# Weight loading by expert in a two-layer mixture-of-experts and attention kernel

**Profiler page.** One profiled execution on the slowest core, in us unless ns is written; L12 is line 12 of the kernel. 1 busy time (PEld: TensorE's weight loads), 2 busy tenths in 40 slices (PEclk: granted clock), 3 DMA queues, 4 the chain that ended last, 5 costly groups with the idle time before them and its releaser, 6 DMA issues.

```text
span 1441.7 us, 30310 instructions
## 1 busy us (share of the span) xinstructions
PE 1234.3 (86%) x8740; PEld 996.6 (69%) x8741; DVE 882.2 (61%) x2258; ACT 744.1 (52%) x1895; POOL 699.4 (49%) x599
## 2 busy tenths in 40 slices
PE   5449999999459999989999999999978059999997
PEld 4238888888346767767676776767666048888887
DVE  6564444444438777777878777787765644444443
ACT  4853333333246667666666666666653443333332
POOL 7215666776214343434434353443443026777775
PEclk9769999999679999999999999999999569999999
DMA  7755666665472606143160614316005954444444
GB/s 246 221 154 119 143 145 145 144 146 114 107 176 54 150 1 155 36 106 83 44 146 0 162 27 101 88 44 131 1 1 201 397 145 74 75 75 74 73 74 59
DMA packets 99973, 159.88 MB, mean 111 GB/s; under 512 B 17808, under 2 KB 61584, under 8 KB 97872
## 3 DMA queue, kind: packets, MB, share of 16 engines
q1 hardware_dynamic: 55024, 110.67, 27.1%
q0 software_dynamic: 27264, 37.82, 16.5%
q10 hardware_dynamic: 17632, 10.75, 2.5%
HBM read 80.55 MB, written 78.66 MB: 110 GB/s over the span
## 4 chain that ended last, share of the span: by engine, by line
PE 64%; DVE 12%; ACT 9%; issue 7%; DMA 5%; SPq 1%; POOL 1%; POOLq 0%; ACTq 0%; DVEq 0%
PE psum L75 15%; PE psum L77 13%; PE psum L76 13%; PE psum L1492 7%; ACT p_rows L1296 5%; DVE negmax L1387 5%; PE psum L1504 4%; PE psum L842 4%; PE psum L1431 3%; PE psum L836 2%; DMA moe_xf<-xt_xf_hot 2%; PE psum L1439 2%; DVE p_rows L1320 1%; DVE xt_xf_hot L701 1%; ACT xt_xf_hot L439 1%
## 5 line engine op out<-in xcount | busy, mean ns | idle before, releaser
L1320 POOL TENSOR_SCALAR p_rows<-p_rows,factor 128x128 f32<-128x128 f32 (+3 forms) x256 | 273.4, 1086 | 413.2 <-DVE factor L1396 413.2
L1296 ACT ACTIVATE p_rows<-psum,negmax 128x512 f32<-128x512 f32 (+3 forms) x512 | 263.3, 534 | 126.0 <-DVE negmax L1387 126.0
L866 ACT ACTIVATE h<-psum 128x512 f32<-128x512 f32 x142 | 84.8, 597 | 326.2 <-PE psum L77 326.2
L1387 DVE TENSOR_REDUCE negmax<-psum 128x1 f32<-128x512 f32 (+3 forms) x512 | 209.4, 481 | 50.9 <-PE psum L1439 50.9
L892 DVE TENSOR_TENSOR xt_lo<-psum,xt_hi 128x256 fp32r<-128x256 f32 x142 | 60.3, 425 | 254.0 <-ACT xt_hi L870 250.5
L535 POOL DMA_INDIRECT xg<-moe_xf,ids x142 | 140.2, 987 | 150.0 <-DVE ids L707 93.8
L1492 PE MATMUL psum<-ident,p_rows 128*128 128x128 f32 x1280 | 165.7, 278 | 25.9 <-ACT p_rows L1296 22.8
L1492 PEld LDWEIGHTS psum<-ident,p_rows 128*128 128x128 f32 x1280 | 146.9, 143 | 42.7 <-ACT p_rows L1296 22.4
L75 PE MATMUL psum<-w_hi,ht_lo 128*128 x568 | 171.1, 301 | 0.5 <-issue 0.2
L76 PE MATMUL psum<-w_lo,ht_hi 128*128 x568 | 158.6, 279 | 0.0
L77 PE MATMUL psum<-w_hi,ht_hi 128*128 x568 | 158.5, 279 | 0.0
(11 more groups left out here) (184 smaller groups left out, 2652.8 us busy)
## 6 DMA issues: line engine op xcount, KB each, us to landing
q_rows<-q_rows_d SPq DMA_DIRECT2D x64, 192.0 KB, 5.4
k_rows<-k_rows_d SPq DMA_DIRECT2D x64, 192.0 KB, 6.0
q_rows_d<-xn_or_qk SPq DMA_DIRECT2D x45, 256.0 KB
kept_w_hi<-w_hi SPq DMA_DIRECT2D x16, 512.0 KB
kept_w_lo<-w_lo SPq DMA_DIRECT2D x16, 512.0 KB
w_hi<-kept_w_hi SPq DMA_DIRECT2D x8, 1024.0 KB, 20.6
w_lo<-kept_w_lo SPq DMA_DIRECT2D x8, 1024.0 KB, 22.9
k_rows_d<-qk_hi SPq DMA_DIRECT2D x30, 256.0 KB
```

Of the source, the lines that this page charges most:

```text
L866: act.activation(m.h[p][:], hb[p][:], ACT.Gelu).then_inc(self.gelu_done, 1)
L1296: last = act.activation(m.rows_of(h)[:, IN_ROWS[i]:IN_ROWS[i] + (i + 1) * P], s[:, AT_QUERY[i]:AT_QUERY[i] + (i + 1) * P], ACT.Exp, bias=m ...
L1320: last = eng.tensor_scalar(m.rows_of(h)[:, cut], m.rows_of(h)[:, cut], m.factor[h % 2][:, i:i + 1], None, ALU.mult)
L1387: dve.tensor_reduce(m.negmax[:, i, h % GH:h % GH + 1], s[:, AT_QUERY[i]:AT_QUERY[i] + (i + 1) * P], AX.X, ALU.max, negate=True).then_inc(s ...
```

**Old kernel.**

| what | before |
|---|---|
| time, median of 3 | 1444.5 us (1443.39 to 1446.55) |
| the profiled execution's own time | 1443.46 us |
| its span in the profile | 1441.7 us |
| TensorE matmul busy | 1234.3 us (86%) |
| VectorE busy | 882.2 us (61%) |
| ScalarE busy | 744.1 us (52%) |
| GpSimd busy | 699.4 us (49%) |
| granted TensorE clock, mean | 0.943 |
| chain that ended last, by engine | PE 64%, DVE 12%, ACT 9%, issue 7%, DMA 5% |

**Computes.**

```python
def ffn(x, ln_gamma, ln_beta, gate_w, w1, w2):        # E = 8 experts, K = 2, C = 256, F = 512
    rn = (xf - mu) * rsqrt(var + EPS) * ln_gamma + ln_beta
    probs = softmax(rn @ gate_w.T)
    rw, sel = top_k(probs, 2)
    comb = sum(one_hot(sel, E) * rw[..., None], axis=1)
    h = gelu(einsum('nc,efc->enf', xf, w1), approximate=False)
    y = einsum('enf,ecf->enc', h, w2)
    return einsum('enc,ne->nc', y, comb)

x = x + 0.5 * ffn(layernorm(x), ...)
x = x + attention(layernorm(x), ...)
x = x + 0.5 * ffn(layernorm(x), ...)
```

**Change tried.** The first layer waits for x before it loads weights, and loads and splits the chunks expert by expert (w1 and w2 of expert 0, then 1, and so on). Four chunks (experts 0 and 1) are split ahead of the tiles, all with TensorE and ScalarE; the other twelve are split in the tile loop, one for each of the first tiles, by ScalarE and VectorE. GpSimd splits none. Two splits instead of four stand before the ranks. The first 16 bodies of the tile loop are written out, and the first 14 tiles each wait for their own expert's weights, by a value made in the routing. The parts are stored in 16 pieces of 1 MB from tile 16 on. The second layer loads experts 0 and 1 first, and the other experts after its normalised groups are stored and x is copied to the sums. The small matmuls for the gate's constants move behind the scores, and the constants that the turning needs are made first.

```diff
+SPLIT_FIRST = 4
+GATED = 14
+WRITTEN_OUT = 16
@@ class Core
     def vector(self, dve):
+        dve.wait_ge(self.const, self.CLEARED)
+        dve.wait_ge(self.small, 48)
+        for k in range(KC):
+            dve.tensor_scalar(self.gw_gamma[:, k, 0:E], self.gw[:, k, :], self.gamma[:, k:k + 1], None, ALU.mult)\
+               .then_inc(self.beta_ready, 1)
+
+    def vector_rest(self, dve):
         dve.wait_ge(self.const, self.CONSTS)
...
@@ class Moe
-    BY_POOL = 9
-    EARLY = (2, 3, 4, 5)
-    AHEAD = 3
-    BEFORE_RANKS = 4
-    PARTS = 4 * E
+    BEFORE_RANKS = 2
+    KEPT = 2 * E
+    HELD_BACK = 2
@@ def sync
-        self.load_weights(sp)
-        sp.wait_ge(self.comb_stored, 32)
...
+        if self.from_kept:
+            for e in range(self.HELD_BACK):
+                self.load_expert(sp, e)
+            for g in range(GROUPS):
+                sp.wait_ge(self.xf_stored[g % len(self.xf)], 16 * (g // len(self.xf) + 1))
+            store_sums()
+            for e in range(self.HELD_BACK, E + 2):
+                sp.wait_ge(self.kept_in[e % 2], 64 * (e // 2))
+                sp.sem_inc(self.expert_in, 1)
+                if e < E:
+                    self.load_expert(sp, e)
+        else:
+            sp.wait_ge(c.x_rows[c.QUARTERS - 1], 16)
+            for n in range(STAGED):
+                self.load_chunk(sp, n)
+            for n in range(STAGED, SPLIT_FIRST + STAGED):
+                sp.wait_ge(self.lo_in_psum, n - STAGED + 1)
+                self.load_chunk(sp, n)
+            store_sums()
+            for n in range(SPLIT_FIRST + STAGED, 2 * E):
+                sp.wait_ge(self.lo_done, n - STAGED - SPLIT_FIRST + 2)
+                self.load_chunk(sp, n)
             self.keep_weights(sp)
...
+    def load_expert(self, sp, e):
+        cut = slice(e * WE, (e + 1) * WE)
+        for p in range(4):
+            sp.dma_start(self.parts[p][:, cut].bitcast(F32), self.kept[p][:, cut]).then_inc(self.kept_in[e % 2], 16)
+
+    def there(self, n):
+        return (self.m.w1, self.m.w2)[n % 2], slice(n // 2 * WE, (n // 2 + 1) * WE)
...
     def keep_weights(self, sp):
...
+        sp.wait_ge(self.lo_done, 2 * E - SPLIT_FIRST + 1)
+        for n in range(self.KEPT):
             p, e = n % 4, n // 4
+            cut = slice(2 * e * WE, 2 * (e + 1) * WE)
+            sp.wait_ge(self.y_done, 3 * n + WRITTEN_OUT)
             sp.dma_start(self.kept[p][:, cut], self.parts[p][:, cut].bitcast(F32)).then_inc(self.kept_out, 16)
...
+    def high_part(self, act, n):
+        m, (w, cut) = self.m, self.there(n)
+        act.wait_ge(self.staged_in[n % STAGED], 16 * (n // STAGED + 1))
+        act.activation(w[0][:, cut], m.staged[n % STAGED][:], ACT.Copy).then_inc(self.hi_done, 1)
+
+    def low_part(self, dve, n):
+        m, (w, cut) = self.m, self.there(n)
+        dve.wait_ge(self.hi_done, n + 1)
+        dve.tensor_tensor(w[1][:, cut], m.staged[n % STAGED][:], w[0][:, cut].bitcast(F32), ALU.subtract)\
+           .then_inc(self.lo_done, 1)
@@ def scalar
-        if not self.from_kept:
-            for n in range(STAGED):
-                self.load_chunk(act, n)
-            for n in range(self.AHEAD):
-                hi(n)
         for q in range(c.QUARTERS):
-            if q and not self.from_kept:
-                hi(self.AHEAD + q - 1)
...
+        weigh()
         if self.from_kept:
...
+            self.high_part(act, 0)
+            for n in range(SPLIT_FIRST):
+                if n + 1 < SPLIT_FIRST:
+                    self.high_part(act, n + 1)
+                normalise(n + 2)
                 low_part(n)
+            for g in range(SPLIT_FIRST + 2, GROUPS):
+                normalise(g)
@@ def pool
-            if not self.from_kept:
-                low_parts(range(done, self.EARLY[q]))
-                done = self.EARLY[q]
@@ def route
+        if self.from_kept:
+            do(dve.tensor_scalar(m.need[:], m.wsel[:, 0:GATED], float(E + 1), None, ALU.add))
+        else:
+            do(dve.tensor_scalar(m.spare_need[:], m.wsel[:, 0:GATED], 2.0, float(2 * E + 3 - SPLIT_FIRST), ALU.mult, ALU.add))
+            do(dve.tensor_scalar(m.need[:], m.spare_need[:], 1.0, None, ALU.max))
+            dve.sem_inc(self.lo_done, 1)
@@ def tensor
             if 1 <= g <= GROUPS:
                 score(g - 1)
+            if g == GROUPS:
+                fixed()
...
-            for n in range(self.BY_POOL, self.BY_POOL + self.BEFORE_RANKS):
+            for n in range(self.BEFORE_RANKS):
                 low_part(n)
...
-        self.wait_weights(pe)
         pe.wait_ge(self.ids_ready, 1)
         self.pe_tiles(pe)
@@ def rounds
-        for j in range(-1, 4):
+        for j in range(-1, WRITTEN_OUT):
             body(0, j, (j >= 0, j >= 1, True, j >= 2))
-        with eng.Fori(0, (NS - 5) // ROUND) as n:
+        with eng.Fori((WRITTEN_OUT - 4) // ROUND, (NS - 5) // ROUND) as n:
@@ def pe_tiles
+                ready, last = (self.expert_in, E) if self.from_kept else (self.lo_done, 2 * E - SPLIT_FIRST + 1)
+                if isinstance(j, int) and j < GATED:
+                    pe.wait_ge(ready, pe.value_load(m.need[0:1, j:j + 1], min_val=1, max_val=last))
+                elif isinstance(j, int) and j == GATED:
+                    pe.wait_ge(ready, last)
@@ def act_tiles
+            if not self.from_kept and isinstance(j, int) and j + 1 + SPLIT_FIRST < 2 * E:
+                self.high_part(act, j + 1 + SPLIT_FIRST)
@@ def dve_tiles
+            if not self.from_kept and isinstance(j, int) and 0 <= j < 2 * E - SPLIT_FIRST:
+                self.low_part(dve, j + SPLIT_FIRST)
```

More of the change, by code:

```diff
@@ L47 @@
 STAGED = 3
+SPLIT_FIRST = 4
+GATED = 14
+WRITTEN_OUT = 16
+assert (WRITTEN_OUT - 4) % ROUND == 0
 class Steps:
@@ L127, in __init__ @@
         self.waited = sem("waited")
-    CONSTS = 14
+    CONSTS, IDENT, CLEARED = 14, 2, 3
     def sync(self, sp):
@@ L141, in pool @@
         c = Steps(pool, self.const)
+        c.did(pool.memset(self.ident[:], 0.0))
+        c.settle()
+        c.did(pool.affine_select(out=self.ident[:], in_=self.ident[:], compare_op=ALU.not_equal, fill=1.0,
+                                 base=0, pattern=[[-1, P]], channel_multiplier=1))
+        assert c.k == self.IDENT
+        c.did(pool.memset(self.gw_gamma[:], 0.0))
+        assert c.k == self.CLEARED
         c.did(pool.memset(self.minus_half[:], -0.5))
-        c.did(pool.memset(self.ident[:], 0.0))
         c.did(pool.memset(self.before[:], 1.0))
@@ L147, in pool @@
         c.did(pool.memset(self.ones_f[:], 1.0))
-        c.did(pool.memset(self.gw_gamma[:], 0.0))
         c.did(pool.memset(self.fresh[:], 1.0))
@@ L157, in pool @@
         c.settle()
-        c.did(pool.affine_select(out=self.ident[:], in_=self.ident[:], compare_op=ALU.not_equal, fill=1.0,
-                                 base=0, pattern=[[-1, P]], channel_multiplier=1))
         c.did(pool.affine_select(out=self.before[:], in_=self.before[:], compare_op=ALU.is_gt, fill=0.0,
@@ L165, in vector @@
     def vector(self, dve):
+        dve.wait_ge(self.const, self.CLEARED)
[4 more added lines that the diff above has]
+    def vector_rest(self, dve):
         dve.wait_ge(self.const, self.CONSTS)
-        dve.wait_ge(self.small, 48)
         dve.memset(self.fresh[:, :, 0:1], 0.0).then_inc(self.beta_ready, 1)
@@ L171, in vector @@
                               ALU.mult, ALU.add).then_inc(self.beta_ready, 1)
-        for k in range(KC):
-            dve.tensor_scalar(self.gw_gamma[:, k, 0:E], self.gw[:, k, :], self.gamma[:, k:k + 1], None, ALU.mult)\
-               .then_inc(self.beta_ready, 1)
         dve.tensor_scalar(self.at_zero[:], self.token[:], 0.0, 0.25, ALU.is_equal, ALU.mult).then_inc(self.beta_ready, 1)
@@ L193, in __init__ @@
         self.ids = sb("ids", [P, NS], I32)
+        self.need = sb("need", [P, GATED], I32)
         self.landed = sb("landed", [P, NS + 1], I32)
@@ L236, in __init__ @@
             self.wsel = sb("wsel", [P, NS], F32)
+            self.spare_need = sb("spare_need", [P, GATED], F32)
             free = [x[:].bitcast(F16) for x in self.shared]
@@ L250 @@
 class Moe:
-    CH = 1024
-    NCH = E * WE // CH
-    BY_POOL = 9
-    EARLY = (2, 3, 4, 5)
-    AHEAD = 3
-    BEFORE_RANKS = 4
-    PARTS = 4 * E
+    BEFORE_RANKS = 2
+    KEPT = 2 * E
+    HELD_BACK = 2
     def __init__(self, core, mem, tag, sums, kept, from_kept):
@@ L268, in __init__ @@
         self.kept, self.from_kept = kept, from_kept
+        assert WE == KC * GT * P
         self.parts = [*mem.w1, *mem.w2]
@@ L280, in __init__ @@
         if from_kept:
-            self.kept_in = sem("kept_in")
+            self.kept_in = two("kept_in")
+            self.expert_in = sem("expert_in")
         else:
@@ L298, in __init__ @@
         self.fixed_done = sem("fixed_done")
-        self.fixed_ready = sem("fixed_ready")
         self.x_in_psum = sem("x_in_psum")
@@ L341, in sync @@
```

(81 more changed lines are left out.)

**Predicted.** With TensorE nearly full in the tile loops, the prediction took the stretches before them (routing, stores, weights) as what could be gained: 18 + 8 - 5 = 21 us, giving 1423.5 us, between 1413 and 1435.

**Outcome.** The edit saved 0.84% of the run time.

The changed kernel takes 1432.46 us (median of 5 runs, 1430.61 to 1434.99), against 1444.5 us (5 runs, 1442.85 to 1448.61): a ratio of 0.9916, 95% interval 0.9899 to 0.9933, or 12 us less. The profiled execution took 1432.46 us, its span is 1430.7 us.

| stage | before, us | after, us | difference |
|---|---|---|---|
| start, to the first tile's first matmul of layer 1 | 99.81 | 87.03 | -12.8 |
| to the first load of attention weights | 269.06 | 275.23 | +6.2 |
| to the second layer's first matmul | 729.55 | 730.78 | +1.2 |
| to the first tile's first matmul of layer 2 | 75.61 | 64.36 | -11.3 |
| to the end | 267.67 | 273.30 | +5.6 |

What follows compares the result with a forecast made beforehand.

Steps and rivals of the forecast that it cites:

- Logits about 10 us earlier: First layer, before the tile loop: with only x ahead of ScalarE's copies out of PSUM, logits come about 10 us earlier.
- The 11 us between the choice of experts and the ranks go away: First layer: two weight splits, done long before, replace four ahead of the ranks in TensorE's queue, so 11 us go.
- The stores of normalised groups become the limit: First layer: ScalarE's eight groups, four splits and their stores limit the one-hot work, at 60 instead of 78.21: 18 us.
- the store behind 16 MB of weights shrinks: Before the second loop: with 4 MB ahead, the 22.63 us store is short; VectorE's routing, about 22 us, limits: 8 us gained.
- Given back 5 us: Tile loops: twelve tiles' ScalarE copy and VectorE subtraction, about 1.1 us each, and weights beside gathers cost 5 us.
- Chunks could come so late: Rival in both loops: VectorE waits on late chunks, twelve tiles per layer take 1.3 us more (31 us); chance of slower 0.05.

**Why the prediction was right in direction and range, and too hopeful by 9 us.**

The prediction was 1423.5 us, 21 us faster, within 1413 to 1435; measured were 1432.5 us, 12 us faster. The main cause of the gain is as forecast: both tile loops start earlier, by 12.8 us in the first layer and by 11.3 us, counted from the layer's start, in the second. The main reason why it is 12 and not 21 is that the loops themselves became 12 us longer (6.2 and 5.6 us), where the sum allowed 5. The gain ahead of the first loop was also 5 us under the forecast 18, and that ahead of the second 3 us over the forecast 8; that these two errors partly cancel is luck.

- **Logits about 10 us earlier because x is loaded ahead of weights.** Right: VectorE's first operation on the logits moved from 38.27 to 26.32 us, 12 us. The trace shows it; no run did this part alone.
- **The 11 us between the choice of experts and the ranks go away.** Right: the ranks' matmul started 11.1 us after the choice before and starts 0.05 us after it now. The margin is small: the two weight splits that still stand ahead were to be done long before, but the last one ended at 37.87 us and the choice at 38.38.
- **The stores of normalised groups become the limit, with the one-hot work at 60 us.** Right mechanism, wrong size: it started at 65.5, so the step gave 12.7 us instead of 18. What the sum left out is that the copy of x to the sums (4 MB, SyncE's queue) had moved ahead too, from 81.9 to 45.2 us, into the same stretch. Beside it a group's store took 7.4 and 8.1 us, and ScalarE stood 4.1 us for a buffer. With that copy alone put behind the stored groups, the last store took 3.2 us, the one-hot work started at 57.5 and the kernel took 1426.1 us (ratio 0.9861), some 8 us less. The Trainium skill, "DMA: Bandwidth & Descriptors", section "Queues, rings and completion order", says that each DMA engine takes turns, packet by packet, between the queues that have work for it. The trace agrees in so far as two queues had work at once and each store took over twice as long; the order of the packets is not shown.
- **Second layer: the store behind 16 MB of weights shrinks and the routing on VectorE becomes the limit, 8 us.** Right, and better than forecast: the one-hot work started 12.1 us earlier after the layer's start (39.9 us after it instead of 52.0). With all weights loaded ahead again it went back to 51.6 us and the kernel to 1441.5 us (ratio 0.9962), so holding back six experts is what brings this. The routing took 19.4 us from the exponential on, not 22: the 22 came from the first layer before the change, where two small operations of VectorE took 1.82 and 2.50 us while GpSimd subtracted weights; without that they took 0.19 and 0.42. The Trainium skill, "SBUF — State Buffer", section "SBUF: two separate sides", says that VectorE and GpSimd share a pair of ports that one instruction holds to its end. The first layer's trace agrees with that in these two rows; no run isolated it.
- **Given back 5 us, for twelve tiles with a copy on ScalarE and a subtraction on VectorE and for weights beside the gathers.** This is the step that failed. The splits named first cost nothing that shows: with constants in place of the expert's value that each early tile waits for (the gate), steady tiles of the first layer that still carried splits took 3.48 us. In the first layer the time from tile 0 to tile 11 hardly grew (45.3 us, 44.5 before), so most of its 6.2 us came later, where the larger stores are; in the second layer these tiles took 46.3 us instead of 40.6, which is all of its loss. What cost time was three things.
  - The gate itself. TensorE's load of the expert's value and its wait on that register leave TensorE idle for 0.2 to 0.9 us ahead of a tile. With constants in their place the idle time around the first tiles of the second layer (1130 to 1230 us) fell from 4.6 to 2.1 us.
  - Weights beside the adds to the sums in HBM. With constants, but with weights still loading, GpSimd stood 4.7 us until an add to the sums had landed, and about 1.2 us when no weights were loading; the next gather is issued behind that add, so it came late. For tiles 0 to 11 of the second layer this and the gate make 46.3 us together, 45.1 and 45.4 with one of them, and 40.6 with neither. That this is also the time before the change is in part chance: tile 0 to tile 2 still takes 1.4 us more than before, at a granted TensorE clock that stays at 0.50 of full speed some 5 us longer, and the nine tile times after that take 1.4 us less.
  - Larger stores. The weights' parts go to HBM in pieces of 1 MB instead of 512 KB, and behind each TensorE stood idle 0.3 to 0.7 us, 8.6 us in all from 147 us to the end of the first layer. With pieces of 512 KB it was 3.0 us, the first layer's loop took 271.4 us instead of 275.2, and the kernel took 1430.9 us (ratio 0.9894).
- **Chunks could come so late that VectorE stands on each of twelve tiles and the kernel ends at 1450 us.** That did not happen: VectorE's subtractions in the changed kernel's tiles show no wait for a chunk, and with constants at the gate the tiles that split weights took about 3.5 us from tile 3 on, but for one of 6.9 us that stood for a gather.

With the three edits together (constants, the copy later, pieces of 512 KB) the kernel took 1421.2 us, ratio 0.9822, 95% interval 0.9793 to 0.9850. The constants need not hold for another input's lists, so that is a measure of the losses and not a kernel to keep.

What stays open: the attention stage took 1.2 us more in the one profile compared, and no run asked why. Whether the gate costs by the load of the value or by the wait on the register was not tried separately. Every tile of both kernels also loads the offset of its weights on TensorE; whether the idle time behind a large store stands at that load was not tried either. Nor was it asked why the granted clock rises later at the start of the second loop.

**What to carry to other kernels.**

When a change pulls one transfer forward, list what the same queue issues behind it: the copy that followed was pulled into a stretch where other stores were awaited, and it took back 8 us. Work that is moved into a loop is paid where the loop's in-order engines wait, so price the new waits (a value loaded for the gate, an add to the sums that lands late, the length of a store) and not only the new instructions. Two delays that hide each other look worthless when one is taken away; take away both before giving either up.

**What the runs showed of the hardware that was not expected.**

- TensorE stands idle ahead of a tile about 3.5 us after a 1 MB store from SBUF is issued (stores at 158.03 and 169.36 us, idle 0.40 us to 162.03 and 0.70 us to 173.69), and so behind all 16 stores, 3.4 to 3.7 us after their issue. What the tile's matmuls wait for on VectorE was ready before the idle time began in these two cases (160.91 and 172.26 us). With 512 KB the longest such idle time was 0.3 us. What it waits for is not in the trace.
- With a load of a value and a wait on a register in each tile, TensorE lost 4.8 us over tiles 0 to 11 even when every awaited value had long been reached (45.4 against 40.6 us).
- An add to the sums by indirect DMA landed late enough beside weight loads that GpSimd's wait for it rose from 1.2 to 4.7 us.
